# Eight transposing DMAs in place of half of TensorE's transposes in the last row group

**Profile.** One profiled execution on the slowest core, in us unless ns is written; L12 is line 12 of the kernel. 1 busy time (PEld: TensorE's weight loads), 2 busy tenths in 40 slices (PEclk: granted clock), 3 DMA queues, 4 the chain that ended last, 5 costly groups with the idle time before them and its releaser, 6 DMA issues.

```text
span 528.5 us, 6722 instructions
## 1 busy us (share of the span) xinstructions
PE 519.6 (98%) x2618; PEld 273.0 (52%) x2618; DVE 313.5 (59%) x469; ACT 195.1 (37%) x361; POOL 96.9 (18%) x185
## 2 busy tenths in 40 slices
PE   8999999999999999999999999999999999999996
PEld 7688656455564444444444444444444444444444
DVE  5897788987798555889879979831031211111122
ACT  3688767888773233233233233311011010010000
POOL 2554000544256463000000000000011100010001
PEclk9999999999999999999999999999999999999999
DMA  8900545958436633323323233303022111112111
GB/s 291 404 22 1 182 176 164 307 189 292 184 120 232 211 134 120 103 100 117 116 84 120 87 113 98 102 0 120 0 81 79 41 64 57 40 41 79 41 40 40
DMA packets 27240, 63.34 MB, mean 120 GB/s; under 512 B 2633, under 2 KB 2889, under 8 KB 27081
## 3 DMA queue, kind: packets, MB, share of 16 engines
q1 hardware_dynamic: 24816, 55.45, 30.9%
q0 software_dynamic: 2240, 7.34, 3.6%
q10 hardware_dynamic: 152, 0.13, 0.1%
HBM read 50.33 MB, written 11.53 MB: 117 GB/s over the span
## 4 chain that ended last, share of the span: by engine, by line
PE 60%; DVE 0%; POOLq 0%; DVEq 0%; issue 0%; POOL 0%
PE ps L1084 31%; PE ps L1061 28%; DVE bb L729 0%; POOLq L49 0%; DVE x1t L891 0%; DVE lnb L881 0%; DVEq L49 0%; DVE bst L884 0%; DVE mv L886 0%; POOL rv L387 0%
## 5 line engine op out<-in xcount | busy, mean ns | idle before, releaser
L1061 PE MATMUL ps<-nat,bb 128*128 128x512 f16 x768 | 166.1, 379 | 0.1
L1061 PEld LDWEIGHTS ps<-nat,bb 128*128 128x128 f16 x768 | 75.0, 98 | 91.0 <-DVE bb L729 0.6
L697 DVE SCALAR_TENSOR_TENSOR lnb<-ps,c,lnb 128x512 f32<-128x512 f32 x31 | 23.2, 747 | 130.5 <-PE ps L1084 130.3
L991 PE MATMUL ps<-q_u,at_hi 128*128 128x512 f16 x256 | 97.0, 379 | 0.0
L991 PE MATMUL ps<-q_u,at_lo 128*128 128x512 f16 x256 | 97.0, 379 | 0.0
L440 ACT ACTIVATE x1t<-lnb,rv 128x512 f32<-128x512 f32 x31 | 25.2, 811 | 173.3 <-POOL rv L360 173.3
L472 ACT ACTIVATE bb<-sa,dk 128x512 f16<-128x512 f32 x64 | 43.9, 716 | 101.9 <-DVE sa L713 57.0
L1084 PE MATMUL ps<-nat,at_hi 128*128 128x512 f16 (+2 forms) x272 | 76.7, 366 | 0.0
L1084 PE MATMUL ps<-q_u,at_hi 128*128 128x512 f16 (+2 forms) x272 | 76.7, 366 | 0.0
L729 DVE SCALAR_TENSOR_TENSOR bb<-sa,dk,bb 128x512 f16<-128x512 f32 x64 | 47.1, 763 | 31.5 <-ACT bb L472 31.2
L353 POOL TENSOR_TENSOR rv<-mv,cst 128x1 f32<-128x1 f32 x15 | 2.9, 190 | 291.1 <-DVE mv L702 291.1
(11 more groups left out here) (105 smaller groups left out, 480.7 us busy)
## 6 DMA issues: line engine op xcount, KB each, us to landing
nat<-in_adj_dram SPq DMA_DIRECT2D x32, 512.0 KB, 7.6
sa<-in_adj_dram SPq DMA_DIRECT2D x32, 512.0 KB, 3.6
lnb<-in_x_dram SPq DMA_DIRECT2D x16, 256.0 KB, 3.2
x_scratch<-x1t POOLq DMA_DIRECT2D x16, 256.0 KB, 2.8
lnb<-x_scratch SPq DMA_DIRECT2D x16, 256.0 KB, 2.7
out_dram<-x1t SPq DMA_DIRECT2D x15, 256.0 KB, 2.0
at_hi<-in_x_dram SPq DMA_DIRECT2D x3, 1024.0 KB, 12.8
z_scratch<-bb POOLq DMA_DIRECT2D x12, 256.0 KB, 3.7
```

What stands on the lines that cost most here:

```text
L697: nc.vector.scalar_tensor_tensor(out=ts[:, i, :], in0=src, scalar=scale, in1=xe[:, i, :], op0=ALU.mult, op1=ALU.add).then_inc(freed, 1)
L991: mm = nc.tensor.matmul(ps[:, m % J, :], a[:, k, m * P:(m + 1) * P], q_sb[:, k, :], start=(k == 0 and a is at_hi), stop=(k == NB - 1 and a ...
L1061: mm = nc.tensor.matmul(ps[:, u_bank(i), :], bb[:, n % 2, a, kk, j * P:(j + 1) * P], z[:, k, t, :], start=(k == 0 and a + t == 0), stop=(k ...
```

**Starting point.**

| | value |
|---|---|
| time, median of 3 runs | 529.79 us |
| profiled execution's own time | 530.59 us |
| its span | 528.5 us |
| TensorE busy | 519.6 us (98%), 2618 instructions |
| VectorE / ScalarE / GpSimd busy | 313.5 / 195.1 / 96.9 us |
| mean granted TensorE clock | 0.998 of full speed |
| TensorE idle between 129 and 200 us | 0 |

**Task.**

```python
# x (2048, 512) f32, adj (2048, 2048) f32
# quantise x (4 bits) and the weight (3 bits), then
support  = relu(matmul(xq, wq) * act_delta * wgt_delta)
q        = act_quant(support)
x1 = layernorm(x + adj @ q * ...)
adj2 = (adj + adj.T) * 0.5 + eye
deg  = sum(adj2, axis=1); dinv = deg ** -0.5
y    = (adj @ (dinv[:, None] * adj2 * dinv[None, :])) @ x1
out  = layernorm(x1 + y)
```

**Patch.** For the last row group (S = 3) the left half of the columns is turned by TensorE as before. Of the right half, ScalarE writes the high fp16 part untransposed into `sa` (with the row sum), VectorE the remainder in place in `nat`, and the sync queue turns both by a transposing DMA per row block j and part: eight DMAs of 128x1024 fp16 (256 KB). The column sums of those eight blocks are taken by VectorE from the turned parts once all eight have landed. As `sa` is in use, the first two pairs are loaded later. The power for the degrees comes on GpSimd after the store of its row block, and x1 of the last four blocks is made one per pair in the second stage. The diff, without its semaphore declarations and renamed counts:

```diff
+        sa_h = sa[:, :, :, :].rearrange("p n k f -> p (n k f)").bitcast(F16).rearrange("p (s c) -> p s c", s=J)
+        nat_l = nat[:, :, :].rearrange("p j n -> p (j n)").bitcast(F16).rearrange("p (j h t c) -> p j h t c", j=J, h=2, t=2)
...
+        def turns(S):
+
+            return NB // 2 if S in DT else NB
+
+        def turned(S):
+
+            return sum(turns(s) for s in range(S))
+
+        def summed(S, j, h):
+
+            return sum(J if s in DT else 2 * J for s in range(S)) + h * J + j
+
+        def split(S, j):
+
+            return J * DT.index(S) + j
...
+                    if h == 1 and S - 1 in DT:
+                        sp.wait_ge(tr_lo[S - 1, j], 16)
+                    else:
+                        sp.wait_ge(tb_ready, turned(S - 1) + 8 * h + 8)
+                        sp.wait_ge(rs_done, summed(S - 1, j, h) + 1)
...
             def load_z(k):
-                sp.wait_ge(tb_ready, NS * NB)
-                sp.wait_ge(rs_done, NS * 2 * J)
+                sp.wait_ge(tb_ready, turned(NS))
+                sp.wait_ge(rs_done, summed(NS, 0, 0))
+                for j in range(J):
+                    sp.wait_ge(tr_lo[NS - 1, j], 16)
...
-                    sp.wait_ge(s1_ready, NB)
+                    for j in range(2 * n, 2 * n + 2):
+                        sp.wait_ge(tr_hi[NS - 1, j], 16)
+                    sp.wait_ge(nl_done, 2 * n + 2)
...
+            def transpose_right(S, *js):
+
+                for j in js:
+                    k, c = slice(H, NB), slice((J * S + j) * P, (J * S + j + 1) * P)
+                    sp.wait_ge(nh_done, split(S, j) + 1)
+                    sp.dma_start_transpose(at_hi[:, k, c], sa_h[:, j, :]).then_inc(tr_hi[S, j], 16)
+                    sp.wait_ge(nl_done, split(S, j) + 1)
+                    sp.dma_start_transpose(at_lo[:, k, c], nat_l[:, j, 1, 0, :]).then_inc(tr_lo[S, j], 16)
...
             load_x(4)
-            load_pair(0)
-            load_pair(1)
             load_x(5)
             load_x(6)
             load_half(3, 0)
             load_x(7)
             load_half(3, 1)
             load_x(8)
-            for m in range(9, NZD + 1):
+            transpose_right(3, 0, 1)
+            load_x(9)
+            transpose_right(3, 2)
+            load_pair(0)
+            transpose_right(3, 3)
+            for m in range(10, NZD + 1):
                 load_x(m)
+            load_pair(1)
...
                 rstd(m, False)
+                z_low(m)
+                store(m)
                 if m == NZD - 1:
                     pool.wait_ge(dg_step, 12)
                     nc.gpsimd.tensor_tensor(dpow[:, :], degm[:, :], nhalf[:, :], ALU.pow).then_inc(dg_pow, 1)
...
+            def right_high(S, *js):
+
+                for j in js:
+                    act.wait_ge(sc_done, S + 1)
+                    act.wait_ge(ld_nat[j][1], 16 * S + 16)
+                    if split(S, j) >= J:
+                        act.wait_ge(tr_hi[DT[DT.index(S) - 1], j], 16)
+                        act.wait_ge(nl_done, split(S, j) - J + 1)
+                    nc.scalar.activation(sa_h[:, j, :], nat[:, j, N // 2:N], ACT.Copy, scale=s_a[:, S:S + 1],
+                                         accum_out=rowsum[:, S * J + j, 1:2]).then_inc(nh_done, 1)
...
             for j in range(J):
                 sum_rows(3, j, 0)
-            sum_rows(3, 0, 1)
-            sum_rows(3, 1, 1)
             x1_out(6)
-            sum_rows(3, 2, 1)
-            sum_rows(3, 3, 1)
-            at_high(3, 0, 1, 2, 3, 4, 5, 6)
+            at_high(3, 0, 1)
+            right_high(3, 0, 1)
+            at_high(3, 2, 3)
+            right_high(3, 2)
+            at_high(3, 4, 5)
             x1_out(7)
-            at_high(3, 7, 8, 9, 10)
+            at_high(3, 6, 7)
+            right_high(3, 3)
             x1_out(8)
-            at_high(3, 11, 12, 13, 14)
             x1_out(9)
-            at_high(3, 15)
             x1_out(10)
             x1_out(11)
             b_high(0)
             b_high(1)
-            x1_out(12)
-            x1_out(13)
-            x1_out(14)
             for n in range(2, NP):
+                if n < 2 + J:
+                    x1_out(NZD + n - 2)
                 b_high(n)
...
-                if n == 2:
-                    x1_out(15)
...
+            def right_low(S, *js):
+
+                for j in js:
+                    dve.wait_ge(nh_done, split(S, j) + 1)
+                    nc.vector.scalar_tensor_tensor(out=nat_l[:, j, 1, 0, :], in0=nat[:, j, N // 2:N], scalar=s_a[:, S:S + 1],
+                                                   in1=sa_h[:, j, :], op0=ALU.mult, op1=ALU.subtract).then_inc(nl_done, 1)
+
+            def last_columns(*ks):
+
+                for k in ks:
+                    if k == H:
+                        for j in range(J):
+                            dve.wait_ge(tr_hi[NS - 1, j], 16)
+                            dve.wait_ge(tr_lo[NS - 1, j], 16)
+                    else:
+                        dve.wait_ge(cs_done, k - H)
+                    nc.vector.tensor_tensor_reduce(bb[:, 1, 0, 0, :], at_hi[:, k, (NS - 1) * F:], at_lo[:, k, (NS - 1) * F:],
+                                                   1.0, 0.0, ALU.add, ALU.add, colsum[:, k, NS - 1:NS]).then_inc(cs_done, 1)
...
             at_low(3, 0, 1)
+            right_low(3, 0, 1)
             moments(7)
...
             at_low(3, 3)
+            right_low(3, 2)
...
-            at_low(3, 6, 7, 8)
+            at_low(3, 6, 7)
             dve.wait_ge(dg_step, 4)
             nc.vector.reciprocal(bsc[:, 2:3], bsc[:, 1:2]).then_inc(dg_step, 1)
+            right_low(3, 3)
+
             moments(9)
-            at_low(3, 9, 10, 11)
-            dve.wait_ge(rs_done, 2 * NB)
+            add(0)
+            moments(10)
+            moments(11)
+            dve.wait_ge(nh_done, J)
+            nc.vector.tensor_scalar(rowsum[:, J * (NS - 1):NB, 1:2], rowsum[:, J * (NS - 1):NB, 1:2], inv_a[:, NS - 1:NS],
+                                    None, ALU.mult).then_inc(rs_scaled, 1)
+            dve.wait_ge(rs_done, summed(NS, 0, 0))
+            dve.wait_ge(rs_scaled, 1)
             nc.vector.scalar_tensor_tensor(out=deg[:, :], in0=rowsum[:, :, 0], scalar=1.0, in1=rowsum[:, :, 1],
                                            op0=ALU.mult, op1=ALU.add).then_inc(dg_step, 1)
-            for S in range(NS - 1):
-                at_low(3, 12 + S)
+            last_columns(*range(H, NB))
+            dve.wait_ge(cs_done, H)
+            for S in range(NS):
                 degree_term(S)
-            at_low(3, 15)
-            degree_term(NS - 1)
-            moments(10)
             dve.wait_ge(dg_step, 10)
             step(dg_step, 11, nc.vector.tensor_scalar(deg[:, :], deg[:, :], 0.5, 1.0, ALU.mult, ALU.add))
             nc.vector.tensor_scalar(degm[:, :], deg[:, :], 1e-30, None, ALU.max).then_inc(dg_step, 1)
-            moments(11)
-            add(0)
             add(1)
...
-            moments(12)
-            add(2)
-            moments(13)
-            add(3)
-            moments(14)
             for n in range(2, NP):
                 G, p = n // H, n % H
-                if n == 3:
-                    moments(15)
-                if n >= 4:
-                    add(n)
+                if n < 2 + J:
+                    moments(NZD + n - 2)
+                add(n)
...
+                        if S in DT and k == H:
+                            pe.wait_ge(tr_hi[S, j], 16)
+                            pe.wait_ge(tr_lo[S, j], 16)
+                        elif j == 0 and (k < H or S not in DT):
+                            pe.wait_ge(at_done, turned(S) + k + 1)
                         times_q(S * J + j, k)
...
             group(1, places([20, 24, 27, 30, 33, 36, 38, 41, 43, 45, 48, 50, 52, 54, 56, 58]))
-            group(2, places([12, 17, 25, 28, 30, 33, 35, 37, 40, 42, 44, 46, 48, 50, 52, 54]))
+            group(2, places([12, 17, 25, 31, 35, 39, 42, 45]))
             group(3, {})
...
-            pe.wait_ge(at_done, NS * NB)
```

More of the change, by code:

```diff
@@ L33, in build @@
     H = NB // 2
+    DT = (3,)
     LOADS = [(0, 1), (1, 1), (2, 2), (4, 4), (8, 4), (12, 4)]
@@ L160, in build @@
         rs_done = sem("rs_done")
+        nh_done = sem("nh_done")
+        nl_done = sem("nl_done")
+        tr_hi = {(S, j): sem(f"tr_hi{S}{j}") for S in DT for j in range(J)}
+        tr_lo = {(S, j): sem(f"tr_lo{S}{j}") for S in DT for j in range(J)}
+        rs_scaled = sem("rs_scaled")
+        cs_done = sem("cs_done")
         x2_ready = sem("x2_ready")
@@ L223, in load_nat @@
                 if S > 0:
-                    sp.wait_ge(tb_ready, (S - 1) * NB + 8 * h + 8)
-                    sp.wait_ge(rs_done, (S - 1) * 2 * J + h * J + j + 1)
+                    if h == 1 and S - 1 in DT:
[3 more added lines that the diff above has]
+                        sp.wait_ge(rs_done, summed(S - 1, j, h) + 1)
```

(21 more changed lines are left out.)

**After the run.** Slower: a run takes 0.91% more time than it did.

The changed kernel takes 534.87 us (median of 4 runs, 533.89 to 535.89) against 529.97 us before (median of 4, 529.7 to 530.63). The ratio is 1.0091, 95% interval 1.0064 to 1.0117: slower by 0.9%, or 4.9 us. The profiled execution, the fastest of the four, took 533.89 us, its span 532.0 us at a mean granted clock of 0.996; the four clocks lie between 0.993 and 0.996, where seven runs of the kernel before gave 0.997 to 1.000.

What follows compares the result with a forecast made beforehand. TensorE was taken to set the pace, with no idle time before the second stage. Removing eight turned blocks gave 529.8 - 3.5 = 526.3 us; with little slack left the forecast was 526.6 us, range 525.7 to 542.

Steps and rivals of the forecast that it cites:

- the strongest way to the other side: Transposing transfers take 5.6 us, ending near 192; first second-stage block near 205, TensorE idles 17 us, about 543 us; slower 0.36.
- Eight turned blocks of 0.44 us each leave the path: TensorE before the second stage: eight blocks of four fp32 transposes go, 8 x 0.44 = 3.5 us off the path.
- Transfers priced like ordinary ones: Sync queue: eight 256 KB transposing transfers at 2.8 us, one after another, take 22 us and end near 170.
- The degree chain: Last transfer to second stage's first block: 8 column sums, 2.9 us GpSimd power, some 5 us small steps; about 13.5 us.
- The tighter wait is the degree: Before the second stage: column sums need all eight transfers; TensorE asks at 188, so transfers ending by 174 cost nothing.
- The rest of the head start: Second stage's first block, ready about 180 before, may come as late as 188, when TensorE asks for it, without cost.

**Why the prediction was wrong.**

The forecast was 526.6 us, range 525.7 to 542, with 0.56 on faster; the kernel took 534.87 us against 529.97, inside the range and on the other side. The range's upper end of 542 lies below the 543 that the forecast itself worked out for the strongest way to the other side.

The main cause, shown by experiment: in the second stage the change makes the last four x1 blocks one per pair, each ahead of the pair's high part on ScalarE. This closes a ring: VectorE's remainder of a pair, its moments of the x1 block, GpSimd's factor, ScalarE's x1, ScalarE's high part of the next pair, and again a remainder. It takes 8.96 us a turn, against the 5.2 us in which TensorE uses up a pair. TensorE idles 3.31 and 1.91 us, and between the two runs 24 products partly at 1.2 GHz (granted clock 0.50), 1.7 us longer; by the trace pair 5 would have come no sooner at full clock, so all 6.9 us are the ring's. With only ScalarE's order within a pair turned round, the whole change took 527.09 us against 530.24, ratio 0.9936; with the new order of these x1 blocks alone put into the kernel before, without any transposing transfer, that took 537.88.

Point by point:

- **Eight turned blocks of 0.44 us each leave the path, 3.5 us.** Right, and slightly low. Counted from the first stage's first product, TensorE reached the second stage in 133.13 us instead of 136.80, 3.67 us less. With the ring cut, the kernel was 3.15 us faster in the medians.
- **Transfers priced like ordinary ones, 2.8 us each in a row, end near 170.** Right in what followed, that no product waits for them, but not in how. A single transfer took longer than 2.8 us, with medians of 3.7 and 5.0 us to landing among other traffic and 7.0 us at most; they overlapped, and all had landed by 165.3. Ordinary 256 KB loads took 3.9 us in the same stretch. The Trainium skill, "Advanced Engine Details and Errata", section "X-Bar Transpose (TRN2)", says that transposing DMAs are as fast as regular ones; these medians bear that out roughly. The strongest way to the other side, transfers of twice the price one after another and a TensorE idle for 17 us ahead of the second stage, did not happen.
- **The degree chain takes 13.5 us behind the last transfer.** Near enough, though it began at 169.7, when VectorE reached the sums after its moments, and not at the last landing: 14.4 us, to 184.12, before TensorE's 188.07. GpSimd's power took 3.90 us of it, priced at 2.9.
- **The tighter wait is the degree; transfers that end by 174 cost nothing.** This is the step that failed. The check stopped at the first block of the second stage. The diff also moved `moments` and `x1_out` of four blocks into the loop of pairs, and no term of the sum and no rival priced that. The wait that counted came 24 us later, at pair 4: VectorE's remainders, at the end of the 8.96 us ring.
- **The rest of the head start was taken as free.** For the new order of the x1 blocks it was: in the kernel before with that order alone the remainder of the first pair (its low fp16 part) started 12.4 us ahead of TensorE, and the gaps were the same, 3.30 and 1.91 us. For the old order it was not. The first pair's remainder used to start 12.3 us ahead of TensorE (179.19 against 191.53) and is now 3.9 us ahead (184.12 against 188.07). In the kernel before, three x1 blocks in a row on ScalarE just fitted: pair 2's remainder started at 199.09 us and TensorE wanted it at 191.53 + 10.4 = 201.9. With the transfers kept and that old order put back the kernel took 535.23 us, with one gap of 6.93 us. So leaving the order alone would not have saved the change; with the high part of each pair ahead of its x1 block it paid.

The ring could have been added up beforehand from the kernel before. Its timelines of the second stage show one turn of it, between pairs 2 and 3, with the fourth block's x1 in between:

```profile
199.09 1.87 DVE L729 SCALAR_TENSOR_TENSOR bb<-sa,dk,bb 128x512 f16<-128x512 f32 x2 [5.42 <-ACT bb L472]
...
202.93 0.56 POOL L358 TENSOR_TENSOR rv<-rv,nhalf 128x1 f32<-128x1 f32 x1
...
203.89 0.81 ACT L440 ACTIVATE x1t<-lnb,rv 128x512 f32<-128x512 f32 x1 [4.22 <-POOL rv L360]
...
206.06 1.87 DVE L729 SCALAR_TENSOR_TENSOR bb<-sa,dk,bb 128x512 f16<-128x512 f32 x2 [3.49 <-ACT bb L472]
```

That turn is 6.97 us, longer than a pair, and was paid once. The change makes TensorE's consumption of four pairs depend on such turns, and each is 2 us longer again. All of that lies in GpSimd's factor, 3.2 us from its first step to ScalarE's x1 where it was 1.2, and VectorE's `add` now runs beside it. What share of the loss this lengthening has was not tried by itself.

**What to carry to other kernels.**

When work is moved into a loop, write down for one turn what each engine's program order makes wait for what, and look for a ring: if its sum is above what the bounding engine uses per turn, the lead is eaten at the rate of the difference, and the stall shows several turns later, not where the change was made. In an in-order queue, put what the bounding engine needs next ahead of what it needs later. A head start ahead of a stage is part of the budget of all that follows; a change that shortens the bounding engine's path and lengthens a side chain spends it twice.

**What the runs showed of the hardware.**

GpSimd's 128x1 power takes 0.56 us alone and 1.61 us beside VectorE's additions on 128x1024 with two operands in SBUF; the step before it goes from 0.18 to 1.12 us. In the changed kernel both end shortly after or between those additions. In all five traces each of GpSimd's 128x1 operations for the factor that took 0.7 us or more has VectorE additions or column sums with two SBUF operands beside it. The Trainium skill, "SBUF — State Buffer", section "Who interferes with whom", says that a VectorE instruction with two SBUF inputs contends with a GpSimd instruction that reads SBUF; these durations agree.

Issuing a transposing DMA of 128x1024 fp16 holds the sync queue for 1.2 to 3.4 us, where an ordinary load of 256 KB holds it for 0.33 us, and for 0.57 us between two of them. The first four hold the queue from 145.13 to 150.91 us, with a pause of 0.4 us, and the load behind them goes out at 150.97. Its traffic is counted in small packets: those under 512 B rose from 2633 to 11080 in the page, 8447 more for eight transfers.

After 3.3 us without work TensorE's granted clock fell to 0.50 little more than 1 us after work had come back, and was at 1.00 again by 217 us; after the gap of 1.91 us no fall is seen. After the gap of 6.93 us in the kernel with the old order the clock was at 0.50 as work came back. The kernels with gaps also scatter more, 533.9 to 535.9, 534.2 to 538.0 and 537.3 to 539.3 us in four runs each, than the one with the high part first, 526.3 to 527.6 us.
